# Loading the prologue's adapters in eight transfers, and one weight in longer rows

## What was changed

The adapters come in eight transfers instead of two, one for each mixing round, each with a semaphore of its own, in rows of 4 KB. Layer 0's B comes in one transfer with rows of 512 bytes; VectorE copies it into the order that the transposes read (`regroup_0`, which stands between VectorE's part of pair 1's halves and `dve_narrow_0`), and the evictions after the transposes write the tail in another order.

```diff
+            nat_s = sb("nat_s", [P, 8, P], stack=area)
...
-                for ob in range(8):
-                    small(nat_0[:, ob].rearrange("p (h r) -> p h r", h=8),
-                          w(0, "ffn_B")[:, P * ob:P * ob + P, :].rearrange("h o r -> o h r"))
+                small(nat_0[:], w(0, "ffn_B").rearrange("h (p s) r -> p h (s r)", s=8))
...
-        SMALL_LOADS = (11, 3, 11, 7)
+        SMALL_LOADS = (4, 3, 11, 7)
...
+            if l == 0:
+                for half in range(2):
+                    hi, lo = (t[:, 0].rearrange("q (h p t) -> q t h p", h=2, t=4)[:, 2 * half:2 * half + 2] for t in (tail_hi, tail_lo))
+                    parts.append((hi, lo, ps[:, (7, 5)[half], :].rearrange("q (t h p) -> q t h p", t=2, h=2)))
...
+        def regroup_0(dve):
+
+            dve.wait_ge(s["small_loaded"], small_count(0))
+            nc.vector.tensor_copy(nat_s[:].rearrange("p s (h r) -> p s h r", h=8),
+                                  nat_0[:].rearrange("p h (s r) -> p s h r", s=8)).then_inc(s["nat_ready"], 1)
...
             pe.wait_ge(s["small_loaded"], small_count(0))
+            pe.wait_ge(s["nat_ready"], 1)
...
-            for ob in range(8):
-                last = tr(ps[:, (7, 5)[ob // 4], P * (ob % 4):P * (ob % 4) + P], nat_0[:, ob], ident[:])
+            for t in range(8):
+                last = tr(ps[:, (7, 5)[t // 4], P * (t % 4):P * (t % 4) + P], nat_s[:, t], ident[:])
...
-            sp.dma_start(mix_in[0][:], w(1, "ffn_lora_A").rearrange("n (c r) d -> c n (r d)", c=8)).then_inc(mix_loaded[0], 16)
-            sp.dma_start(mix_in[1][:], w(1, "ffn_lora_B").rearrange("n (c o) r -> c n (o r)", c=8)).then_inc(mix_loaded[1], 16)
+            for t in range(4):
+                sp.dma_start(mix_in[0][:, L * t:L * t + L], w(1, "ffn_lora_A").rearrange("n (c r) d -> r c n d", c=8)[t]) \
+                    .then_inc(mix_loaded[t], 16)
+            rows_b = w(1, "ffn_lora_B").rearrange("n (c t o) r -> t c n (o r)", c=8, t=4)
+            for t in range(4):
+                sp.dma_start(mix_in[1][:, L * t:L * t + L], rows_b[t]).then_inc(mix_loaded[4 + t], 16)
...
-            if t % 4 == 0:
-                pe.wait_ge(mix_loaded[t // 4], 16)
+            pe.wait_ge(mix_loaded[t], 16)
```

More of the change, by code:

```diff
@@ L229, in build @@
             small_loaded narrow_pe wide_pe raw_act raw_dve shared_ready bias_row kernel_loaded kernel_act kernel_dve
-            gate_loaded gate_ready mix_pe mix_act mix_stored mixed_loaded mixed_act mixed_dve base_act base_dve
+            gate_loaded gate_ready mix_pe mix_act mix_stored mixed_loaded mixed_act mixed_dve base_act base_dve nat_ready
             cleared sq_forms modw_T modw_out forms_hi
@@ L241, in build @@
         raw_loaded = [sem(f"raw_loaded{t}") for t in range(4)]
-        mix_loaded = [sem(f"mix_loaded_{m}") for m in "ab"]
+        mix_loaded = [sem(f"mix_loaded{t}") for t in range(8)]
         fin_loaded = [sem(f"fin_loaded{n}") for n in range(HELD)]
@@ L1447, in narrow_parts @@
                                   ps[:, WIDE_BANKS[b], 0:width * kn].rearrange("p (k w) -> p k w", w=width)))
-            if l in (0, 2):
-                for blk, rows in ((0, P),) if l == 0 else ((0, P), (1, 96)):
+            if l == 0:
+                for half in range(2):
+                    hi, lo = (t[:, 0].rearrange("q (h p t) -> q t h p", h=2, t=4)[:, 2 * half:2 * half + 2] for t in (tail_hi, tail_lo))
+                    parts.append((hi, lo, ps[:, (7, 5)[half], :].rearrange("q (t h p) -> q t h p", t=2, h=2)))
+            if l == 2:
+                for blk, rows in ((0, P), (1, 96)):
                     for half in range(2):
                         hi, lo = (natural(t[0:rows, blk])[:, 256 * half:256 * half + 256] for t in (tail_hi, tail_lo))
-                        bank = (7, 5)[half] if l == 0 else WIDE_BANKS[2 * blk + half]
+                        bank = WIDE_BANKS[2 * blk + half]
                         parts.append((hi, lo, ps[0:rows, bank, :].rearrange("p (m h) -> p m h", h=2)))
@@ L2208, in _ @@
             dve_halves(dve, 0, 1, 1)
+            regroup_0(dve)
             dve_narrow_0(dve)
```

## The computation

```python
def _L0_ffn_ref(x, A, B, Wr, br):             # A [8,16,1024], B [8,1024,16]
    scores = H * softmax(einsum('bsd,hd->bsh', x, Wr) + br)
    low = einsum('bsd,hrd->bshr', x, A)
    return SCALING * einsum('bshr,hor,bsh->bso', low, B, scores)
...
def _L1_ffn_ref(x, gate, kernel, bias, lora_A, lora_B, ...):
    # gate [8,16], lora_A [16,32,1024], lora_B [16,1024,32]
    A_eff = einsum('bn,nri->bri', gate, lora_A)
    B_eff = einsum('bn,nor->bor', gate, lora_B)
    ...
x = x + _L0_ffn_ref(_L0_cond_ref(x, ...), ...)
x = x + _L1_ffn_ref(_L1_cond_ref(x, ...), ...)
```

## Baseline

| what | before |
|---|---|
| median of 3 runs | 1878.03 us (1872.78 to 1879.24) |
| the profiled execution's own time | 1876.48 us |
| its span | 1874.6 us |
| TensorE busy in the span | 1747.2 us (93%) |
| first matmul of mixing / first transpose of `pe_narrow_0` | 40.14 us / 79.63 us |
| from 50 to 110 us: TensorE busy, granted clock, DMA share | 43.10 of 60 us, 0.72, 0.58 |
| from 110 to 400 us: TensorE busy, granted clock, DMA share | 259.35 of 290 us, 0.95, 0.61 |

### Its profile

One profiled execution on the slowest core, in us unless ns is written; L12 is line 12 of the kernel. 1 busy time (PEld: TensorE's weight loads), 2 busy tenths in 40 slices (PEclk: granted clock), 3 DMA queues, 4 the chain that ended last, 5 costly groups with the idle time before them and its releaser, 6 DMA issues.

```text
span 1874.6 us, 25936 instructions
## 1 busy us (share of the span) xinstructions
PE 1747.2 (93%) x9224; PEld 1447.1 (77%) x9224; DVE 844.2 (45%) x2338; ACT 643.5 (34%) x1198; POOL 58.1 (3%) x99
## 2 busy tenths in 40 slices
PE   5788998978999999999899999999998999999995
PEld 4677777767888888888688888888776888888873
DVE  5145555554333333355634444443555334433327
ACT  2245555533333233334532223333244333233310
POOL 2000000010000000001000000000002000000000
PEclk9699999978999999999899999999998999999995
DMA  6657566628332233224422222222133332232218
GB/s 121 136 119 176 132 151 142 148 68 123 87 85 71 79 82 92 70 61 110 129 76 65 77 54 78 74 57 76 36 98 69 87 84 79 66 85 79 76 44 336
DMA packets 227625, 181.76 MB, mean 97 GB/s; under 512 B 176184, under 2 KB 187672, under 8 KB 227294
## 3 DMA queue, kind: packets, MB, share of 16 engines
q1 hardware_dynamic: 222142, 173.35, 36.5%
q10 hardware_dynamic: 2640, 5.26, 0.9%
q0 software_dynamic: 2768, 2.13, 0.8%
HBM read 108.34 MB, written 42.99 MB: 81 GB/s over the span
## 4 chain that ended last, share of the span: by engine, by line
PE 50%; issue 21%; DVE 3%; ACT 1%; POOL 1%; DMA 1%; POOLq 0%
PE ps L1001 46%; PE ps L1135 2%; DVE w_lo L1478 1%; PE ps L1087 1%; DVE x_last L2005 1%; DMA raw<-in_L_ffn_W 1%; POOL limes_rep L1930 0%; ACT w_hi L1474 0%; PE ps L2062 0%; PE ps L2053 0%; PE ps L1870 0%; PE ps L1078 0%; ACT tail_hi L1637 0%; DVE tail_lo L1478 0%; DVE tail_lo L1627 0%
## 5 line engine op out<-in xcount | busy, mean ns | idle before, releaser
L1001 PE MATMUL ps<-xp_hi,filt 128*128 128x512 f32 x1024 | 334.5, 408 | 16.6 <-DMA filt<-filt 14.7
L1001 PE MATMUL ps<-w_hi,y_hi 128*128 128x512 f32 x768 | 308.2, 401 | 0.0
L1001 PE MATMUL ps<-w_hi,y_lo 128*128 128x512 f32 x768 | 304.1, 396 | 0.0
L1001 PE MATMUL ps<-w_lo,y_hi 128*128 128x512 f32 x768 | 303.8, 396 | 0.0
L1001 PEld LDWEIGHTS ps<-xp_hi,filt 128*128 128x128 f32 x1024 | 191.2, 193 | 60.6 <-DMA filt<-filt 14.3
L768 DVE SCALAR_TENSOR_TENSOR xp_lo<-ps,mods_pair,xp_hi 128x512 fp32r<-128x512 f32 x128 | 96.4, 753 | 259.9 <-ACT xp_hi L433 258.0
L1001 PE MATMUL ps<-xp_lo,filt 128*128 128x512 f32 x512 | 205.6, 402 | 0.0
L433 ACT ACTIVATE xp_hi<-ps,mods_pair 128x512 fp32r<-128x512 f32 x128 | 88.4, 691 | 340.1 <-PE ps L1001 340.0
L449 ACT ACTIVATE y_nat<-ps,mods_pair 128x512 f32<-128x512 f32 x128 | 100.0, 781 | 235.5 <-PE ps L1001 235.5
L1001 PEld LDWEIGHTS ps<-w_lo,y_hi 128*128 128x128 f32 x768 | 144.8, 189 | 34.7
L1001 PEld LDWEIGHTS ps<-w_hi,y_hi 128*128 128x128 f32 x768 | 144.9, 189 | 30.9
(11 more groups left out here) (327 smaller groups left out, 2866.7 us busy)
## 6 DMA issues: line engine op xcount, KB each, us to landing
x_in<-x_state SPq DMA_DIRECT2D x96, 256.0 KB, 3.8
x_res<-x_state SPq DMA_DIRECT2D x48, 512.0 KB, 3.9
x_state<-x_res SPq DMA_DIRECT2D x46, 512.0 KB, 2.9
filt<-filt SPq DMA_DIRECT2D x128, 128.0 KB, 2.7
filt<-filt SPq DMA_DIRECT2D x128, 96.0 KB, 2.5
raw<-in_x SPq DMA_DIRECT2D x16, 512.0 KB, 5.3
x_res<-in_x SPq DMA_DIRECT2D x16, 512.0 KB, 4.0
x_state<-raw SPq DMA_DIRECT2D x16, 512.0 KB, 3.5
```

The source lines that it names most:

```text
L1001: ins = nc.tensor.matmul(out, st[x0], mv[x1], start=first and t == 0, stop=last and t == 2, **kw)
```

## Timing with the edit

New time over old: 0.9971, so close to no change.

| what | before | after |
|---|---|---|
| median of 20 runs each | 1876.49 us | 1869.99 us |
| lowest to highest | 1872.78 to 1881.12 | 1863.68 to 1879.03 |
| the profiled execution's own time, its span | 1876.48, 1874.6 us | 1865.43, 1863.6 us |
| first transpose of `pe_narrow_0` | 79.63 us | 68.89 us |
| from the first transpose to the end of the span | 1795.0 us | 1794.7 us |

The ratio after to before is 0.9971, with a 95% interval of 0.9959 to 0.9982: 5.4 us faster by the ratio, 6.5 us by the medians. The two profiled executions differ by more, 11.0 us of span: the one after was the second fastest of its 20 runs, the one before lies at the median of its own. They also say where: the first transpose comes 10.7 us earlier, and what follows it is equally long.

A forecast was written before the change was run, and what follows sets the result against it. From about 50 to 80 us transfers, not TensorE, bound the prologue; transposes 10 to 14 us earlier, perhaps 1 or 2 more by clock, less perhaps 1 for the tail, carry through as about 13 us: 1865 us, range 1857 to 1872.

The forecast's parts named there:

- all of the earlier start reaches the end: Loop after the prologue: bound by TensorE, 93% busy, so an earlier start carries to the end, about 13 us.
- B's rows of 64 bytes held the queue: SyncE's queue in the prologue: 52.79 us issuing B's eight transfers, so pair 1's x is issued only at 62.89 us.
- the forecast's own rival: Prologue: DMA engines limit transfers, x lands no earlier, regrouping (2 us) and tail writes (4 us) add: 1884 us; slower, chance 0.03.
- round 4's wait: TensorE's mixing round 4: its 5.09 us wait for the second adapter tile goes with 4-KB rows, starting 5.1 us earlier.
- the queue would be free long before 35 us: SyncE's queue: with 1,024 rows of 512 bytes replacing 8,192 of 64, free long before 35 us.
- x there by about 45: Pair 1's x, next in SyncE's program after B: there by about 45 us.
- the x wait of 8.74 us: ScalarE in the prologue: its 8.74 us wait for pair 1's x, ahead of the evictions of rounds 5 to 7, goes.
- the transposes would start at 66 to 70 us: Prologue's end: transposes after the last eviction start at about 66 to 70 us instead of 79.63, 10 to 14 us earlier.
- the slower of the two cases: Mixing rounds: 3.67 us each as after the wait, transposes at about 70 us; the other case 2.10 us, about 66.
- a faster clock: TensorE in the transposes: a faster clock may add 1 or 2 us of gain.
- regrouping costs 1 to 2 us: VectorE's regrouping copy, 1,024 elements a partition: estimated at 1 to 2 us, mostly beside TensorE.
- the tail's eviction 1 us more: The tail's strided eviction, 2.13 us before the change: may cost 1 us more.

## Review

### Why the prediction was right in its direction and too large in size

It forecast 1865 us, 13 us less than the 1878.03 it started from; measured were 1869.99 against 1876.49, 6.5 us less. It gave a chance of 0.90 to a gain of over 0.3%; the measured ratio, 0.9971, is just short of that. The step that failed is the last one, that all of the earlier start reaches the end.

The main cause of the gain is that the adapters came in eight transfers with rows of 4 KB instead of two with rows of 16 KB. With this alone the kernel took 1869.47 us, 0.9957 of before (0.9938 to 0.9976); with layer 0's B alone in 512-byte rows 1874.31 us, 0.9995 (0.9979 to 1.0010). From 12 to 30 us the DMA engines moved 136 to 183 GB/s in the six traces with the adapters' shorter rows and 116 to 126 in the five with the longer. With the adapters alone ScalarE started on pair 1's x at 62.65 us instead of 71.73, and the transposes of layer 0's weights, which follow the last round of mixing, started at 70.61 instead of 79.63. With B changed too, nothing waited for x any more, and they started at 68.89. Whether it is the rows' length or the number of transfers that counts is not shown.

Why only 6.5 of these 10.7 us are in the median is shown in part. The traced execution of the changed kernel, at 1865.43 us, was the second fastest of 20. In the kernel before, waits for transfers hide some of how late TensorE is. In the changed kernel no engine waits for a transfer from 40 us to the first transpose, so the time depends on when TensorE is granted its full clock, and that differs from execution to execution. In one trace the clock came at about 40 us and the transposes at 68.89; in a second trace of the same kernel at about 52 us and 74.64; with 45 small transposes added on TensorE ahead of the mixing, in a third, after 60 us and at 79.21, with no gain left. With the first four rounds of mixing issued twice, the kernels before and after took 1879.82 and 1879.75 us: with more work for TensorE ahead of round 4 no gain is seen, though the intervals allow for some 5 us.

That the kernel before hides such lateness is seen for added work: with two mixing rounds issued twice, 4.3 us more on TensorE in its trace, ScalarE still waited 9.55 us for x there and the transposes came at 77.85 us; the runs gave 1.0010 (0.9992 to 1.0028), which allows for a cost of up to 5 us. For the late clock itself it is argued only, as no trace of the kernel before caught one: the latest ScalarE was ready for x in the traces with undoubled rounds is 65.0 us, and before the change x lands at about 71.7. How often the clock is late isn't known; it was in 3 of 11 traces, of all the kernels. The spread of the runs says little: 15.4 and 15.3 us in two sets of the changed kernel, and 8.3 to 14.4 in five sets of the kernel before.

Part of the spread is elsewhere: the rest of the kernel, from the transposes to the end, took 1792.6 to 1801.6 us in the traces, and in the second trace of the changed kernel 6.9 of its 12.6 us arose there, half in the first 379 us after the transposes start and half in the last 504. And with the 45 small transposes, even the nine faster of twelve runs, with a median of 1867.3 us, were only 6.0 us below the kernel before beside them. So the late clock is not shown to be the whole of the missing 4 us, and the split stays open.

Step by step:

- That B's rows of 64 bytes held the queue, so that pair 1's x came late: wrong in the main. With B alone in 512-byte rows the queue was held until 53.77 us instead of 62.89, and x landed only in time for a start at 69.22 instead of 71.73: issued 9 us earlier, it was there 2.5 us earlier, as the forecast's own rival has it, in which the transfers themselves hold x back. The eight issues of B, charged with 52.79 us before, stood behind 4 MB in 16-KB rows; with 4-KB rows ahead of them the same eight took 26.48 us and x was issued at 54.97. Only both changes together brought it to 40.79. That the transposes came out as forecast is in part luck: the adapters' shorter rows, to which it gave 5.1 us of round 4's wait and nothing of x's, did most of it.
- That the queue would be free long before 35 us and x there by about 45: too early for the queue, which was held until 40.79 us; x was there by 55.46, when ScalarE reached it, and no earlier need arose.
- That round 4's wait of 5.09 us and the x wait of 8.74 us would go: right, both are absent after.
- That the transposes would start at 66 to 70 us: right for the trace, 68.89. The clock fell in between, after a wait of 2.19 us, and rounds 5 to 7 took 3.4 us each, the slower of the two cases that it priced.
- That the transposes would gain 1 to 2 us by a faster clock: no. They take 0.49 us each as before, at a granted clock of 0.50.
- That regrouping costs 1 to 2 us beside TensorE, and the tail's eviction 1 us more: both too high. The copy took 0.68 us, nine microseconds ahead of the first transpose, and the eviction 2.03 us against 2.13.
- That an earlier start carries to the end, about 13 us: the step that failed, in size. It carries in the first pair of traces, 10.7 of 11.0 us; over all runs 6.5. The forecast took TensorE's rate ahead of round 4 as fixed, from one trace of a kernel in which a wait of 5 us and one of 9 stood behind it. In the changed kernel that rate moved the transposes by 5.75 us between two traces. How much of the missing 4 us this is, and how much arises behind the transposes, stays open.

The Trainium skill's page "TensorE: Matmul & The Clock Gate", in Part 1 under "What's actually happening", says that the number of matmuls that run at the lower clock differs between runs of the same kernel, and that this costs under 1% of a typical span. These traces agree: 5.75 us of 1863.6 is 0.31%. But that is half of the 10.7 us that this change won in its first trace.

### What to carry to other kernels

When a queue seems to be held by one transfer, look at what stands ahead of it in the same queue: the long issue is where the queue stands still, which need not be what holds it. Here a transfer of 4 KB was charged with 43.66 us. A stage that waits for transfers can hide the variation of the engines ahead of the wait; take the waits away and that variation is on the path. So the gain in a pair of traces is the gain of their executions, and the median of many runs may hold only part of it. Before trusting a difference of some microseconds, read the durations of equal instructions in two traces of the same kernel.

### What the hardware showed unexpectedly

- The adapters' 4 MB moved faster in eight transfers with rows of 4 KB than in two with rows of 16 KB (136 to 183 against 116 to 126 GB/s from 12 to 30 us), but the size of a packet alone does not explain it. By the traces' records of packets in the first 75 us, a packet of 16,384 bytes took 1244 ns (median) in the kernel before, and one of 4,096 bytes 214 ns after: 13.2 and 19.1 bytes per ns. Yet the packets of 4,096 bytes in the kernel before took 309 ns, 13.3 bytes per ns, no faster than its long ones, and those of the kernel with the adapters alone 264 ns, 15.5 bytes per ns. The Trainium skill's page "DMA: Bandwidth & Descriptors", in "SWDGE vs HWDGE vs iDMA", says that a packet is preferably at most 4096 bytes. No run here shows whether that is the reason.
- TensorE was granted half its clock for 38 us while it was busy for 37.34 of them (22 to 60 us of the changed kernel with 45 small transposes added on TensorE), after a short stretch at full clock. A busy TensorE is no sign of the full clock.
- The view by windows prints a granted clock of 1.00 for the second trace of the changed kernel from 40 to 50 us, where a round takes 3.51 us and elsewhere 2.05. There the durations of equal instructions tell the clock; the printed number does not.
